# A convolution gate over 32 images: ScalarE sums earlier, the last ReLU comes later, and VectorE checks the peaks behind its third group

## The chip, the cores and the metric

The kernel runs on one core of a Trainium2 chip. The metric is the device time of one launch, in microseconds (us). The time of the kernel before is the median of three runs.

## The reference

The input `x` is 32 images of 512 channels with 56 x 56 pixels, float32; `W1` and `W3` are 512 x 512.

```python
def _gn(v, G=32, eps=1e-5):
    B_, C_, H_, W_ = v.shape
    g = v.reshape(B_, G, C_ // G, H_, W_)
    m = jnp.mean(g, axis=(2, 3, 4), keepdims=True)
    s = jnp.var(g, axis=(2, 3, 4), keepdims=True)
    return ((g - m) / jnp.sqrt(s + eps)).reshape(v.shape)

def _L0_conv_ref(x, W1, W3):
    x = jax.nn.relu(x)
    avg_region = jnp.mean(x, axis=(2, 3), keepdims=True)
    peak_region = jnp.max(x, axis=(2, 3), keepdims=True)
    x = jnp.where(peak_region - avg_region < 0.5, 0.0, x)
    cmax = jnp.max(x, axis=1, keepdims=True)
    cmean = jnp.mean(x, axis=1, keepdims=True)
    bb = 1.0 - jnp.exp(-jnp.abs(cmax - cmean))
    x = bb * x
    x_max = jnp.max(x, axis=(2, 3), keepdims=True)
    pooled = jnp.mean(x, axis=(2, 3))
    control1 = jax.nn.sigmoid(pooled @ W1.T)[:, :, None, None]
    control3 = jax.nn.relu(pooled @ W3.T)
    control3 = jnp.where(control3 < 1.0, 1.2, control3)[:, :, None, None]
    thres = control1 * control3 * x_max
    return jnp.where(x < thres, 0.0, x)

x = x + _L0_conv_ref(_gn(x), W1, W3)
```

## The kernel before, in words

An image is four tiles (t = 0 to 3) of 128 channels, one on each partition, by 3136 pixels. Three images are in SBUF at a time (`xs`). Tiles 0 and 1 are worked on in place; the ReLU of tiles 2 and 3 goes into `rs`, which is double buffered, so that their x stays. The program is one block for each engine, and in each block the order is written out by hand; semaphores tie them. All engines work on image s, on what is left of image s-1, and on the beginning of image s+1.

For image s+1, ScalarE (ACT) takes the sum of squares of each half tile (`square_half`, L433) and TensorE (PE) the sum of x (`sum_x`, L331). `row_means` (L443) and `group_stats` (L342, L345) turn them into group statistics, `copy_group` (L451) copies these, and GpSimd (POOL) makes `rstd` and `shift` of them in six small operations (`affine`, L761 to L771). ScalarE then does the ReLU with them (`relu`, L457), one instruction for a tile.

For image s, TensorE transposes 25 blocks of 128 pixels in 13 steps of two (`turn`, L288; the last step has one), and VectorE (DVE) takes the maximum over channels of each step (`block_max`, L632). There are two PSUM buffers, so that `turn(i)` waits for `block_max(i-2)`. The mean over channels comes from TensorE (L298, L306) by way of two copies of ScalarE (L462, L466). The pixels are cut into four groups g = 0 to 3 (768, 768, 768 and 832 pixels). For each group VectorE makes the difference (`differ`, L642), ScalarE turns it into the gate `bb` (`gate_values`, three small instructions, L471 to L475), TensorE spreads `bb` over the partitions (`spread`, L318), and VectorE multiplies each tile by it and takes the maximum (`gate`, L649). ScalarE sums the gated tiles (`pool_sum`, L482): for each tile one sum over groups 0 and 1 (j = 0, 1536 pixels), one over group 2 and one over group 3.

When all twelve sums of an image are there, TensorE multiplies them by the weights (`control_products`, L360), ScalarE copies the rows (`copy_control`, L486), TensorE turns them (L368), VectorE copies them (L659) and works out `thres` (L676), and then applies it in four long instructions (`keep_tile`, L680). In the next image's stretch GpSimd adds x to the tiles kept in `rs` (L788) and starts accumulating DMAs for the others (L779); SP issues the stores and the loads of image s+3.

`peaks`, `margins` and `find_fails` of VectorE (L583 to L593) look at the ReLU of image s+1: whether a channel has a peak over its mean in its first 96 pixels. TensorE counts the channels that have none (L352), `read_count` (L598) copies the count and `settle_channels` loads it into a register (L621) and branches: with a count of zero it only raises `r_final` (L626), which `turn(s+1, 0)` of TensorE waits for. These stand among the gates of groups 2 and 3 of image s.

The end of ScalarE's list for an image reads (L521 to L537):

```python
gate_values(s, 1)
relu(s + 1, RELU_ORDER[1])
relu(s + 1, RELU_ORDER[2])
gate_values(s, 2)
pool_sum(s, 0, 0)
relu(s + 1, RELU_ORDER[3])
gate_values(s, 3)
for t in range(1, T):
    pool_sum(s, 0, t)
```

Of the kernel before, what the change touches and what calls it, by code (L numbers as in the profile page):

```python
# [6 lines left out]
BF16 = mybir.dt.bfloat16  # L7
I32 = mybir.dt.int32
ALU = mybir.AluOpType
# [3 lines left out]
P = 128  # L13
# [32 lines left out]
def gated_sparsifier(nc, x, w1, w3, out):  # L46
# [23 lines left out]
    with ExitStack() as ctx:  # L70
# [12 lines left out]
        junk = sb("junk", [P, HALF], BF16)  # L83
# [15 lines left out]
        squares = sb("squares", [P, 2, T])  # L99
# [7 lines left out]
        mrs = sb("mrs", [P, T])  # L107
# [172 lines left out]
        def _(pe):  # L280
# [57 lines left out]
            def group_stats(s):  # L338
                pe.wait_ge(row_mean_ready, s + 1)
                if s > 1:  # L340
                    pe.wait_ge(logits_ready, s - 1)
                pe.matmul(ps_group[:, 0, :], group_pick[:, :], row_mean[:, :], start=True, stop=True)  # L342
                pe.wait_ge(squared, 2 * T * (s + 1))
                for h in range(2):
                    mm = pe.matmul(ps_group[:, 1, :], group_avg[:, :], squares[:, h, :], start=(h == 0),  # L345
                                   stop=(h == 1), skip_group_check=True)
                mm.then_inc(group_sums, 1)
# [77 lines left out]
        def _(act):  # L425
# [3 lines left out]
            def square_half(s, n, h):  # L429
                t = LOAD_ORDER[n]  # L430
                act.wait_ge(x_loaded[s % XR][t][h], 16 * (s // XR + 1))
                junk_step.wait()
                junk_step.step(act.activation(junk[:, :], half(x_tile(s, t), h), ACT.Square,  # L433
                                              scale=float(HW) ** -0.5, accum_out=squares[:, h, t:t + 1]))

            def square_tile(s, n):
                for h in range(2):
                    square_half(s, n, h)

            def row_means(s):  # L440
                act.wait_ge(sx_summed, s + 1)
                junk_step.wait()
                steps.step(act.activation(junk[:, 0:XCHUNK], ps_rowsum, ACT.Identity,  # L443
                                          scale=1.0 / (PER_GROUP * HW), accum_out=row_sum[:, :]))
# [48 lines left out]
            for n in range(T):  # L493
                square_tile(0, n)
# [6 lines left out]
            for s in range(B):  # L501
                has_next = s + 1 < B
                if has_next:
                    square_half(s + 1, 0, 0)
                if s > 0:
                    copy_control(s - 1)
                if has_next:
                    square_half(s + 1, 0, 1)
                if s > 0:
                    control_exp(s - 1)  # L510
                if has_next:
                    square_tile(s + 1, 1)
                copy_mean_rows(s)
                if has_next:
                    square_tile(s + 1, 2)
                copy_means(s)
                if has_next:
                    square_tile(s + 1, 3)
# [10 lines left out]
                pool_sum(s, 0, 0)  # L529
                if has_next:  # L530
                    relu(s + 1, RELU_ORDER[3])
                gate_values(s, 3)
                for t in range(1, T):
                    pool_sum(s, 0, t)
# [7 lines left out]
        def _(dve):  # L542
# [144 lines left out]
            for s in range(B):  # L687
# [62 lines left out]
        def _(pool):  # L750
# [8 lines left out]
            def affine(s):  # L759
# [50 lines left out]
```

## Time and profile before

| | |
|---|---|
| median of three runs | 1692.47 us (1690.44 to 1693.3) |
| the profiled execution | 1694.59 us |
| its span | 1692.8 us |
| TensorE, share busy | 75% |
| VectorE, share busy | 86% |
| ScalarE, share busy | 80% |
| GpSimd, share busy | 36% |
| mean granted clock of TensorE | 0.868 of full speed |

The span runs from the first to the last instruction of the core; the time of the execution has 1.8 us around it. A busy time is the union of an engine's instructions. The idle time before an instruction stands in brackets with what ended it. A granted clock of 1.0 is TensorE at 2.4 GHz, one of 0.5 is 1.2 GHz. A matmul's row is longer than the time until the next can start, since they are pipelined.

### The profile page before, as it was taken

The numbers are of one execution on the slowest core, as the hardware profiler recorded it, in microseconds if no ns is written. First come the engines' busy times: TensorE is split into PE (matmuls) and PEld (weight loads), VectorE is DVE, ScalarE is ACT, GpSimd is POOL, SyncE is SP. The second block draws the span as 40 slices with busy tenths as digits, with TensorE's granted clock in tenths as the row PEclk, the third lists the DMA queues.
The fourth block names the chain that finished last, engine by engine and source line by source line (L and its number), as shares of the span: only waits on it lengthen the run. The fifth ranks groups of instructions, "written<-read, shape, count | busy, mean of one in ns | idle before, by whom it ended". The sixth has DMA issues, their size and how long they took to land.

```text
span 1692.8 us, 26138 instructions
## 1 busy us (share of the span) xinstructions
PE 1266.6 (75%) x9888; PEld 883.0 (52%) x9888; DVE 1459.9 (86%) x2192; ACT 1355.9 (80%) x2177; POOL 610.5 (36%) x446
## 2 busy tenths in 40 slices
PE   3788777887777888777788877778877778877761
PEld 1555455555555555455555555555545555555550
DVE  2588889988889898888998888998888989888896
ACT  6788888788888788888878888888888888888821
POOL 0032334442344442244443243443233444224440
PEclk8988888998788998888898888899888899888885
DMA  9259999999999999999999999999999999999973
GB/s 394 112 127 318 340 355 311 291 314 303 338 350 324 287 316 301 339 343 341 299 303 307 316 343 346 299 309 313 311 342 351 318 299 316 292 340 342 302 228 152
DMA packets 93345, 517.64 MB, mean 306 GB/s; under 512 B 10272, under 2 KB 10272, under 8 KB 93216
## 3 DMA queue, kind: packets, MB, share of 16 engines
q1 hardware_dynamic: 75360, 416.38, 61.1%
q0 software_dynamic: 17856, 99.56, 30.1%
q8 instruction: 78, 1.28, 0.3%
q14 instruction: 51, 0.42, 0.1%
HBM read 310.38 MB, written 205.52 MB: 305 GB/s over the span
## 4 chain that ended last, share of the span: by engine, by line
PE 40%; POOL 28%; ACT 20%; DVE 7%; issue 3%; DMA 1%; DVEq 0%; SPq 0%; ACTq 0%
POOL xs L788 25%; PE ps_gate L331 11%; PE ps_gate L298 10%; PE ps_turn L288 8%; ACT rs L482 6%; ACT rs L457 6%; ACT xs L482 4%; PE ps_gate L318 3%; PE ps_gate L360 2%; PE ps_gate L368 2%; POOL rstd L767 2%; PE ps_gate L306 2%; DVE xs L649 2%; ACT junk L433 1%; DVE max_and_mean L632 1%
## 5 line engine op out<-in xcount | busy, mean ns | idle before, releaser
L632 DVE TENSOR_REDUCE max_and_mean<-ps_turn 128x2 f32<-128x1024 f32 x384 | 463.6, 1218 | 31.8 <-PE ps_turn L288 28.1
L288 PE MATMUL ps_turn<-ident,xs 128*128 128x128 f32 (+1 forms) x1600 | 359.6, 311 | 175.2 <-DVE max_and_mean L632 112.0
L788 POOL TENSOR_TENSOR xs<-xs,rs 128x1568 f32<-128x1568 f32 x124 | 433.3, 3531 | 1.8 <-DVE rs L680 1.8
L779 POOL DMA_DIRECT2D xs<-in_x x124 | 111.5, 968 | 889.4 <-DVE xs L680 796.9
L433 ACT ACTIVATE junk<-xs 128x1568 bf16<-128x1568 f32 x256 | 385.4, 1505 | 9.8 <-ACT junk L433 0.4
L318 PE MATMUL ps_gate<-ident,bb 128*128 128x128 f32 (+1 forms) x1600 | 272.2, 332 | 156.3 <-ACT bb L475 150.8
L288 PE MATMUL ps_turn<-ident,rs 128*128 128x128 f32 (+1 forms) x1600 | 345.7, 302 | 0.0
L318 PEld LDWEIGHTS ps_gate<-ident,bb 128*128 128x128 f32 (+1 forms) x1600 | 248.8, 239 | 175.9 <-DVE ymax_parts L649 163.7
L288 PEld LDWEIGHTS ps_turn<-ident,xs 128*128 128x128 f32 (+1 forms) x1600 | 209.0, 155 | 248.2 <-DVE max_and_mean L632 158.4
L649 DVE CUSTOM_DVE_ANT_0 xs<-xs,ps_gate 128x768 f32<-128x768 f32 (+1 forms) x256 | 243.1, 958 | 48.7 <-PE ps_gate L318 48.5
L457 ACT ACTIVATE xs<-xs,shift,rstd 128x3136 f32<-128x3136 f32 x64 | 192.0, 3001 | 86.0 <-POOL shift L771 80.8
L649 DVE CUSTOM_DVE_ANT_0 rs<-rs,ps_gate 128x768 f32<-128x768 f32 (+1 forms) x256 | 241.0, 960 | 7.2 <-issue 7.2
L457 ACT ACTIVATE rs<-xs,shift,rstd 128x3136 f32<-128x3136 f32 x64 | 192.1, 3001 | 60.5 <-POOL xs L788 60.5
L288 PEld LDWEIGHTS ps_turn<-ident,rs 128*128 128x128 f32 (+1 forms) x1600 | 229.6, 157 | 1.0
L680 DVE SCALAR_TENSOR_TENSOR rs<-rs,thres 128x3136 f32<-128x3136 f32 x64 | 222.3, 3477 | 0.0
L680 DVE SCALAR_TENSOR_TENSOR xs<-xs,thres 128x3136 f32<-128x3136 f32 x64 | 220.3, 3482 | 1.1
L331 PE MATMUL ps_gate<-xs,sel 128*32 128x448 f32 x1792 | 206.2, 544 | 12.2 <-DMA xs<-in_x 12.2
L482 ACT ACTIVATE xs<-xs 128x1536 f32<-128x1536 f32 (+2 forms) x192 | 203.1, 1058 | 1.2 <-DVE ymax_parts L649 1.2
L482 ACT ACTIVATE rs<-rs 128x1536 f32<-128x1536 f32 (+2 forms) x192 | 203.1, 1059 | 0.0
L331 PEld LDWEIGHTS ps_gate<-xs,sel 128*32 128x32 f32 x1792 | 62.7, 110 | 110.7 <-issue 110.1
L298 PE MATMUL ps_gate<-xs,chan_avg 128*32 128x512 f32 (+1 forms) x896 | 116.1, 543 | 0.0
L298 PE MATMUL ps_gate<-rs,chan_avg 128*32 128x512 f32 (+1 forms) x896 | 115.3, 539 | 0.0
(80 smaller groups left out, 955.7 us busy)
## 6 DMA issues: line engine op xcount, KB each, us to landing
xs<-in_x SPq DMA_DIRECT2D x260, 784.0 KB, 13.7
out<-xs SPq DMA_DIRECT2D x256, 784.0 KB, 8.2
xs<-in_x POOLq DMA_DIRECT2D x124, 784.0 KB, 10.9
rs<-in_L_conv_W SPq DMA_DIRECT2D x2, 1024.0 KB, 17.5
```

The lines of the kernel that those rows point to most:

```text
L288: mm = pe.transpose(ps_turn[0:w, n % 2, b - 2 * i, P * t:P * (t + 1)], r_tile(s, t)[:, P * b:P * b + w], ident[:, :])
L298: mm = pe.matmul(ps_mean_rows[32 * k:32 * k + 32, 0:w], chan_avg[:, 31 - j:63 - j], r_tile(s, t)[:, MEAN_ROW * j:MEAN_ROW * j + w], start= ...
L318: mm = pe.matmul(ps_gate[:, g % 2, first:first + w], bb[0:w, b:b + 1].to_broadcast([w, P]), ident[0:w, 0:w], start=True, stop=True)
L331: mm = pe.matmul(ps_rowsum[32 * k:32 * k + 32, :], sel[:, t, :], x_tile(s, t)[:, XCHUNK * c:XCHUNK * (c + 1)], start=(q < 4), stop=(q >= N ...
L433: junk_step.step(act.activation(junk[:, :], half(x_tile(s, t), h), ACT.Square, scale=float(HW) ** -0.5, accum_out=squares[:, h, t:t + 1]))
L457: act.activation(r_tile(s, t), x_tile(s, t), ACT.Relu, bias=shift[:, t:t + 1], scale=rstd[:, t:t + 1], accum_out=rsum[:, t:t + 1]).then_in ...
L482: act.activation(y, y, ACT.Identity, accum_out=pooled[:, t, j:j + 1]).then_inc(pooled_ready, 1)
L632: ins = dve.tensor_reduce(max_and_mean[:, 2 * i:2 * i + 2, 0], ps_turn[:, n % 2, :, :], AX.X, ALU.max)
L649: dve.tensor_tensor_reduce(out=y, in0=y, in1=ps_gate[:, g % 2, 0:n], scale=1.0, scalar=0.0, op0=ALU.mult, op1=ALU.max, accum_out=ymax_part ...
L680: dve.scalar_tensor_tensor(r, r, thres[:, t:t + 1], r, ALU.is_ge, ALU.mult).then_inc(kept, 1)
L779: pool.dma_start(half(x_tile(s - 1, t), h), dram_half(x_tiles, s - 1, t, h), accum_op=ALU.add).then_inc(x_added[(s - 1) % XR][t][h], 16)
L788: pool.tensor_tensor(o, o, half(r_tile(s - 1, t), h), ALU.add).then_inc(added, 1)
```

## The change

ScalarE: the sums of group 0 and 1 of tiles 0, 1 and 2 and the last gate values go ahead of the last ReLU; the sum of tile 3 comes behind it. The squares of all tiles but the first are taken in one instruction for a tile in place of two; the copy of the mean rows goes behind the third tile's squares and the copy of the means behind the fourth's. The unused output of the squares is FP8 and not BF16. VectorE: the fourth gate of group 2 goes ahead of `peaks`, and `settle_channels` directly behind `read_count`, with one gate of group 3 ahead of it where there were two. GpSimd: the sign of the row sum is turned on ScalarE, so that `shift` is one product and `affine` has five operations. TensorE's second product for the squares has one column in place of four.

```diff
-            def square_half(s, n, h):
+            def square(s, t, cols, part):
+                junk_step.wait()
+                junk_step.step(act.activation(junk[:, cols], x_tile(s, t)[:, cols], ACT.Square,
+                                              scale=float(HW) ** -0.5, accum_out=squares[:, part:part + 1],
+                                              saturate=False))
+
+            def square_half(s, h):
+                t = LOAD_ORDER[0]
+                act.wait_ge(x_loaded[s % XR][t][h], 16 * (s // XR + 1))
+                square(s, t, slice(HALF * h, HALF * (h + 1)), t if h == 0 else T)
+
+            def square_tile(s, n):
                 t = LOAD_ORDER[n]
-                act.wait_ge(x_loaded[s % XR][t][h], 16 * (s // XR + 1))
-                junk_step.wait()
-                junk_step.step(act.activation(junk[:, :], half(x_tile(s, t), h), ACT.Square,
-                                              scale=float(HW) ** -0.5, accum_out=squares[:, h, t:t + 1]))
-
-            def square_tile(s, n):
-                for h in range(2):
-                    square_half(s, n, h)
+                wait_loaded(act, s, t)
+                square(s, t, slice(0, HW), t)
...
                 if has_next:
                     square_tile(s + 1, 1)
+                    square_tile(s + 1, 2)
                 copy_mean_rows(s)
                 if has_next:
-                    square_tile(s + 1, 2)
+                    square_tile(s + 1, 3)
                 copy_means(s)
                 if has_next:
-                    square_tile(s + 1, 3)
                     row_means(s + 1)
...
                 gate_values(s, 2)
-                pool_sum(s, 0, 0)
+                for t in range(3):
+                    pool_sum(s, 0, t)
+                gate_values(s, 3)
                 if has_next:
                     relu(s + 1, RELU_ORDER[3])
-                gate_values(s, 3)
-                for t in range(1, T):
-                    pool_sum(s, 0, t)
+                pool_sum(s, 0, 3)
...
-                gate(s, 2, 0)
-                gate(s, 2, 1)
-                gate(s, 2, 2)
+                for t in range(T):
+                    gate(s, 2, t)
                 if nxt < B:
                     peaks(nxt)
-                gate(s, 2, 3)
-                if nxt < B:
                     margins(nxt)
                     find_fails(nxt)
                 gate(s, 3, 0)
                 if nxt < B:
                     read_count(nxt)
-                gate(s, 3, 1)
-                if nxt < B:
                     settle_channels(nxt)
-                gate(s, 3, 2)
-                gate(s, 3, 3)
+                for t in range(1, T):
+                    gate(s, 3, t)
                 top(s)
...
-                steps.step(pool.tensor_tensor(mrs[:, :], gst[:, 0, :], rstd[:, :], ALU.mult))
-                steps.wait()
-                pool.tensor_scalar(shift[:, :], mrs[:, :], -1.0, 1.0, ALU.mult, ALU.mult).then_inc(affine_ready, 1)
+                pool.tensor_tensor(shift[:, :], gst[:, 0, :], rstd[:, :], ALU.mult).then_inc(affine_ready, 1)
```

ScalarE, the end of the first image's list, before (`rs` is the ReLU of tiles 2 and 3, `pooled` the sums):

```order
25 L471 ACTIVATE absd<-diff 128x6
26 L473 ACTIVATE absd<-absd 128x6
27 L475 ACTIVATE bb<-absd,ones 128x6
28 L482 ACTIVATE xs,pooled<-xs 128x1536
29 L457 ACTIVATE rs,rsum<-xs,shift,rstd 128x3136
30 L471 ACTIVATE absd<-diff 128x7
31 L473 ACTIVATE absd<-absd 128x7
32 L475 ACTIVATE bb<-absd,ones 128x7
33 L482 ACTIVATE xs,pooled<-xs 128x1536
34 L482 ACTIVATE rs,pooled<-rs 128x1536 x2
```

The same place in the changed kernel (its lines have moved by six):

```order
26 L477 ACTIVATE absd<-diff 128x6
27 L479 ACTIVATE absd<-absd 128x6
28 L481 ACTIVATE bb<-absd,ones 128x6
29 L488 ACTIVATE xs,pooled<-xs 128x1536 x2
30 L488 ACTIVATE rs,pooled<-rs 128x1536
31 L477 ACTIVATE absd<-diff 128x7
32 L479 ACTIVATE absd<-absd 128x7
33 L481 ACTIVATE bb<-absd,ones 128x7
34 L463 ACTIVATE rs,rsum<-xs,shift,rstd 128x3136
35 L488 ACTIVATE rs,pooled<-rs 128x1536
```

Two sums and the three gate values have moved ahead of the ReLU.

VectorE, the gates of groups 2 and 3 of the first image, before (`ISA xs,ymax_parts` or `rs,ymax_parts` is a gate, `fails` the result of the check, `flag` the count):

```order
82 L583 TENSOR_REDUCE peak<-xs 128x2
83 L584 TENSOR_REDUCE peak<-rs 128x2
84 L649 ISA rs,ymax_parts<-rs,ps_gate 128x768
...
86 L588 SCALAR_TENSOR_TENSOR margin<-rsum,peak 128x4
87 L593 TENSOR_SCALAR fails<-margin 128x4
88 L649 ISA xs,ymax_parts<-xs,ps_gate 128x832
...
90 L598 CAST flag<-ps_gate 1x1
91 L649 ISA xs,ymax_parts<-xs,ps_gate 128x832
...
93 L621 TENSOR_LOAD flag
...
104 L649 ISA rs,ymax_parts<-rs,ps_gate 128x832
```

The same place in the changed kernel:

```order
82 L657 ISA rs,ymax_parts<-rs,ps_gate 128x768
...
84 L591 TENSOR_REDUCE peak<-xs 128x2
85 L592 TENSOR_REDUCE peak<-rs 128x2
86 L596 SCALAR_TENSOR_TENSOR margin<-rsum,peak 128x4
87 L601 TENSOR_SCALAR fails<-margin 128x4
88 L657 ISA xs,ymax_parts<-xs,ps_gate 128x832
...
90 L606 CAST flag<-ps_gate 1x1
91 L629 TENSOR_LOAD flag
...
102 L657 ISA xs,ymax_parts<-xs,ps_gate 128x832
...
104 L657 ISA rs,ymax_parts<-rs,ps_gate 128x832
```

The last gate of group 2 now stands ahead of the peaks, and the load of the flag has one gate less between itself and the count.

## Rows read from the trace of the kernel before

**Rows 1.** The page's first part: busy us, share of the span, instructions

```profile
PE 1266.6 (75%) x9888; PEld 883.0 (52%) x9888; DVE 1459.9 (86%) x2192; ACT 1355.9 (80%) x2177; POOL 610.5 (36%) x446
```

**Rows 2.** One line's instructions: the threshold of each image on VectorE

```profile
L676 DVE TENSOR_TENSOR thres<-control x32: 161/163/165, 100.3 to 1660.1; 128x4 f32<-128x4 f32 x32
```

**Rows 3.** Timeline of ScalarE, image A: start, us, instruction, idle before it

```profile
860.27 0.60 ACT L462 ACTIVATE rows<-ps_gate 128x512 f32<-128x512 f32 x1 [1.69 <-PE ps_gate L298]
...
883.30 1.47 ACT L482 ACTIVATE xs<-xs 128x1536 f32<-128x1536 f32 x1
...
886.59 3.00 ACT L457 ACTIVATE rs<-xs,shift,rstd 128x3136 f32<-128x3136 f32 x1 [1.72 <-POOL xs L788]
...
890.05 0.30 ACT L475 ACTIVATE bb<-absd,ones 128x7 f32<-128x7 f32 x1
...
901.48 1.49 ACT L433 ACTIVATE junk<-xs 128x1568 bf16<-128x1568 f32 x1
...
902.97 0.57 ACT L486 ACTIVATE rows<-ps_gate 128x512 f32<-128x512 f32 x1
```

**Rows 4.** Timeline of VectorE, image A

```profile
885.58 0.94 DVE L649 CUSTOM_DVE_ANT_0 rs<-rs,ps_gate 128x768 f32<-128x768 f32 x1
...
890.62 0.34 DVE L583 TENSOR_REDUCE peak<-xs 128x2 f32<-128x192 f32 x1
...
892.20 0.17 DVE L593 TENSOR_SCALAR fails<-margin 128x4 f32<-128x4 f32 x1
894.06 1.02 DVE L649 CUSTOM_DVE_ANT_0 xs<-xs,ps_gate 128x832 f32<-128x832 f32 x1 [1.69 <-PE ps_gate L318]
...
895.00 0.14 DVE L598 CAST flag<-ps_gate 1x1 int32<-1x1 f32 x1
...
896.25 1.02 DVE L649 CUSTOM_DVE_ANT_0 rs<-rs,ps_gate 128x832 f32<-128x832 f32 x1 [0.16 <-issue]
...
898.34 3.65 DVE L632 TENSOR_REDUCE max_and_mean<-ps_turn 128x2 f32<-128x1024 f32 x3
```

**Rows 5.** Timeline of TensorE, image A

```profile
890.50 3.52 PE L318 MATMUL ps_gate<-ident,bb 128*128 128x128 f32 x14 [4.83 <-ACT bb L475]
...
896.17 0.69 PE L288 MATMUL ps_turn<-ident,xs 128*128 128x128 f32 x2 [1.88 <-DVEq L626]
...
899.61 0.44 PE L288 MATMUL ps_turn<-ident,xs 128*128 128x128 f32 x2
...
900.63 2.02 PE L360 MATMUL ps_gate<-wt,pooled 128*3 128x512 f32 x16
```

**Rows 6.** Timeline of TensorE, the next image, B

```profile
949.39 0.69 PE L288 MATMUL ps_turn<-ident,xs 128*128 128x128 f32 x2 [0.70 <-DVE max_and_mean L632]
...
951.29 3.13 PE L360 MATMUL ps_gate<-wt,pooled 128*3 128x512 f32 x16
```

**Rows 7.** Timeline of TensorE, an early image, C

```profile
143.97 0.69 PE L288 MATMUL ps_turn<-ident,xs 128*128 128x128 f32 x2 [0.58 <-DVE max_and_mean L632]
...
145.40 1.90 PE L360 MATMUL ps_gate<-wt,pooled 128*3 128x512 f32 x16
```

**Rows 8.** Stretches, TensorE alone: us, busy, granted clock, DMA share, GB/s

```profile
900.60:902.70 2.10, 2.05 (x17) 1.00 1.01 424
...
951.20:954.50 3.30, 3.21 (x17) 0.60 1.01 420
```

**Rows 9.** Line L486: the product that its copy waited for (us, times)

```profile
  PE ps_gate L360: 17.3, 17
```

**Rows 10.** Line L621: the load of the flag, ns (min/median/max)

```profile
L621 DVEq TENSOR_LOAD <-flag x32: 302/308/851, 41.8 to 1598.6; - x32
```

**Rows 11.** Groups of instructions: busy, mean ns, idle before

```profile
L769 POOL TENSOR_TENSOR mrs<-gst,rstd 128x4 f32<-128x4 f32 x32 | 6.4, 201 | 2.5
```

**Rows 12.** Timeline of ScalarE, the first image's ReLU and the last image

```profile
28.02 3.00 ACT L457 ACTIVATE xs<-xs,shift,rstd 128x3136 f32<-128x3136 f32 x1 [5.22 <-DVE wt L577]
...
1643.78 0.21 ACT L471 ACTIVATE absd<-diff 128x7 f32<-128x7 f32 x1 [3.98 <-DVE diff L642]
```

More of the change, by code:

```diff
@@ L6 @@
 F32 = mybir.dt.float32
-BF16 = mybir.dt.bfloat16
+FP8 = mybir.dt.float8e4
 I32 = mybir.dt.int32
@@ L82, in gated_sparsifier @@
         wt = sb("wt", [P, 2, T, C])
-        junk = sb("junk", [P, HALF], BF16)
+        junk = sb("junk", [P, HW], FP8)
         rows = sb("rows", [P, C])
@@ L98, in gated_sparsifier @@
         half_neg = sb("half_neg", [P, T])
-        squares = sb("squares", [P, 2, T])
+        squares = sb("squares", [P, T + 1])
         row_sum = sb("row_sum", [P, 1])
@@ L106, in gated_sparsifier @@
         rstd = sb("rstd", [P, T])
-        mrs = sb("mrs", [P, T])
         shift = sb("shift", [P, T])
@@ L342, in group_stats @@
                 pe.matmul(ps_group[:, 0, :], group_pick[:, :], row_mean[:, :], start=True, stop=True)
-                pe.wait_ge(squared, 2 * T * (s + 1))
-                for h in range(2):
-                    mm = pe.matmul(ps_group[:, 1, :], group_avg[:, :], squares[:, h, :], start=(h == 0),
-                                   stop=(h == 1), skip_group_check=True)
-                mm.then_inc(group_sums, 1)
+                pe.wait_ge(squared, (T + 1) * (s + 1))
+                first = LOAD_ORDER[0]
+                pe.matmul(ps_group[:, 1, :], group_avg[:, :], squares[:, 0:T], start=True, stop=False,
+                          skip_group_check=True)
+                pe.matmul(ps_group[:, 1, first:first + 1], group_avg[:, :], squares[:, T:T + 1],
+                          start=False, stop=True, skip_group_check=True).then_inc(group_sums, 1)
             def count_fails(s):
@@ L427, in _ @@
             junk_step = Steps(act, squared)
-            def square_half(s, n, h):
-                t = LOAD_ORDER[n]
-                act.wait_ge(x_loaded[s % XR][t][h], 16 * (s // XR + 1))
-                junk_step.wait()
-                junk_step.step(act.activation(junk[:, :], half(x_tile(s, t), h), ACT.Square,
-                                              scale=float(HW) ** -0.5, accum_out=squares[:, h, t:t + 1]))
-            def square_tile(s, n):
-                for h in range(2):
-                    square_half(s, n, h)
+            def square(s, t, cols, part):
[8 more added lines that the diff above has]
+            def square_tile(s, n):
+                t = LOAD_ORDER[n]
+                wait_loaded(act, s, t)
+                square(s, t, slice(0, HW), t)
             def row_means(s):
@@ L443, in row_means @@
                 steps.step(act.activation(junk[:, 0:XCHUNK], ps_rowsum, ACT.Identity,
-                                          scale=1.0 / (PER_GROUP * HW), accum_out=row_sum[:, :]))
+                                          scale=-1.0 / (PER_GROUP * HW), accum_out=row_sum[:, :],
+                                          saturate=False))
                 steps.wait()
@@ L492, in _ @@
             act.wait_ge(consts_ready, 1)
-            for n in range(T):
+            for h in range(2):
+                square_half(0, h)
+            for n in range(1, T):
                 square_tile(0, n)
@@ L503, in _ @@
                 if has_next:
-                    square_half(s + 1, 0, 0)
+                    square_half(s + 1, 0)
                 if s > 0:
@@ L507, in _ @@
                 if has_next:
-                    square_half(s + 1, 0, 1)
+                    square_half(s + 1, 1)
                 if s > 0:
```

## The prediction

> **What bounds the kernel now.** The page first: no engine is full. VectorE is busy for 86%, ScalarE for 80%, TensorE for 75% [rows 1], so the bound is a ring of waits that closes once for each image. I take the thresholds as its clock: they stand 32 times between 100.3 and 1660.1 us [rows 2], 1559.8 / 31 = 50.32 us for an image. In the timelines image A (threshold at 905.65) took 49.85 us from the threshold before it and image B 51.5. The end of the ring is what to read. ScalarE's last sum ends at 901.5, a half square of 1.49 us follows, and the copy of the control rows starts at 902.97 [rows 3]; 2.7 us later there is a threshold. The copy also needs TensorE's control products, which stand behind three `turn` steps. The third of these waits for a PSUM buffer that VectorE frees behind its last gate. So ScalarE's sums race against VectorE's gates and TensorE's third turn. In 17 of 32 images the copy waits for TensorE [rows 9].
>
> What decides that race is TensorE's clock. In A turns 0 and 1 start at 896.17 at the low clock, turn 2 follows at 899.61 without a wait, the clock is up, and the products take 2.02 us at a granted 1.00 [rows 5, 8]. In B turn 2 comes 0.70 us after the end of turn 1; the clock stays low, turn 2 takes 1.90 us, and the products take 3.13 us at 0.60 [rows 6, 8]. In C the wait was 0.58 us and the clock rose in turn 2: 1.90 us [rows 7].
>
> **ScalarE's end.** Now: sum of tile 0 at 883.30, then 1.72 us idle until GpSimd frees the buffer of the ReLU at 886.59, the last gate values (bb) at 890.35 [rows 3]. Changed: the sum of tile 2 needs VectorE's third gate of group 1, done at 885.58 + 0.94 = 886.5 [rows 4]. It ends near 888.0; the gate values take 0.76 us (886.59 + 3.00 to 890.35), so bb is there at 888.8, **1.5 us earlier**. The ReLU starts at 888.7 without its idle time and ends at 891.8, **2.1 us later**. Now three sums of 1.47 us and eight shorter ones run from 890.26 to 901.5, so the eight take 6.8. Changed, one of 1.47 and the eight are left behind the ReLU: ScalarE's last sum ends at 900.0, 1.5 us earlier. By ScalarE alone the copy would start at 901.5 and an image take 48.4 us. That is the most that the change can give: 1.9 us x 30.
>
> **VectorE.** Its order up to the third gate of group 2 stays and ends at 890.62. The fourth gate takes it to 891.5, so `peaks` waits 0.3 us for the ReLU; `fails` ends near 892.9, where it ended at 892.37. Group 3's first gate waited until 894.06 for TensorE's `spread` [rows 4]. That one starts with bb, so 1.6 us earlier, and ends by 892.4 even at its present 3.52 us [rows 5]. The gate starts at 892.85, **1.2 us earlier**. Then comes the price: the flag's copy ends at 895.14 and the gate behind the branch starts at 896.25 [rows 4], 1.11 us for loading, testing and raising `r_final`. A gate of 0.94 us lay over this and left 0.16 us idle; now all of it shows, **0.95 us in each image**. So VectorE ends group 3 only 1.2 - 0.95 = 0.3 us earlier, and the first of the block maxima, which now starts at 898.34, at 898.05.
>
> The load of the flag is 0.31 us in the median and 0.85 at worst [rows 10]. By the Trainium skill ("DMA: Bandwidth & Descriptors", section on latency and other measured facts) such a load has a floor near 0.6 us; the rows stand at half of that. By the page 0.3 us more would show and VectorE would gain nothing.
>
> **TensorE.** `r_final` comes 1.2 us earlier, so turns 0 and 1 start at 894.95. Both ran at the low clock in A: 3.44 us from the first to turn 2 [rows 5]; they end near 898.6. Turn 2 needs the first block maximum: 898.05 + 1.22 + 0.05 = 899.3. So **a wait of 0.7 us appears between turn 1 and turn 2 in every image**, because the flag now stops VectorE and not TensorE. By sequencing: from `r_final` VectorE needs three gates, the maximum of maxima and one block maximum, 4.4 us, where it needed two gates and 3.4.
>
> From here two outcomes. *Clock low*, as in B: turn 2 is 1.90, the products 3.13: 899.3 + 1.9 + 3.1 = 904.3, the copy at 904.4 against 902.97 in A. An image takes 49.85 + 1.4 = 51.2. *Clock up*, as in A: 899.3 + 1.0 + 2.0 = 902.3, the copy at 902.4, an image 49.3.
>
> I take the low clock. A closer estimate of the wait, from A's rows: turn 2 starts 2.09 us (896.25 to 898.34, two gates and the maximum of maxima) + 0.95 (a third gate) + 1.22 + 0.05 after the first gate behind the branch, which starts 0.08 after turn 0: 4.39 us. Turns 0 and 1 take 3.44 us and 0.2 for the tail of the row (0.69, where the next can start after 0.49): 3.64. The wait is 0.75 us, on B's side (0.70) and not on C's (0.58). In A and its like nothing was idle there. And ahead of turn 0 TensorE idles as now: `spread` is over by 892.4 and the next turn starts at 894.95, so turns 0 and 1 run low again.
>
> **What is hidden.** The squares as one instruction save ScalarE some 0.3 us for each of three tiles (two halves take 3.4 us from start to start, one ReLU of the size 3.1). But the copy of the mean rows, which ScalarE reached 1.69 us before TensorE had them [rows 3], now stands behind 3.1 us more of squares, and comes 1.4 us later than it could. Cover: TensorE does half of `sum_x` between the mean rows and the products that read the copy, and the end of `sum_x`, not ScalarE, then sets the row sums. Without that cover it costs 0 to 1.4 us. FP8 output: the nearest rows are these ACTIVATEs, BF16 at 1568 elements and float32 at 3136, both near 1 ns for an element; I take nothing, with 0.3 us of a tile as the bound. One operation less in `affine` is 0.20 + 0.09 = 0.29 us [rows 11]; the ReLU and GpSimd's additions start that much earlier, but the ring now goes over VectorE, so it hides. Whole tiles want both halves loaded earlier than now, while stores and loads follow GpSimd and hardly move. ScalarE's rows above wait for no load; how much reserve they had no row says, so it is a rival.
>
> **Ends.** The first image's last square ends 1.5 us later; behind it ScalarE waits 5.22 us for the weights [rows 12], whose transposes stand behind the statistics: 0 to 1.4, I take 0.7. The last image has no ReLU: two sums go into the 3.98 us of idle time [rows 12], up to 2.9 us less; I take 2.5. Together -1.8 us.
>
> **Sum.** 30 images x (51.2 - 50.33) = +26.1; -1.8; +24.3. The profiled execution goes from 1694.6 to 1718.9; it was 2.1 over the median, so the median goes to **1717 us**, +1.4%. For the sign, 0.2% (3.4 us) is about what a measurement of this kernel tells from no change.
>
> **Rivals.**
> 1. *The clock rises in turn 2.* Then 49.3 in most images and, where turn 2 itself is still low, near 50: I take 49.5 in the mean. 30 x (49.5 - 50.33) - 1.8 = -26.7: 1666 us. For it: C, where 0.58 us of waiting did no harm, and the wait is uncertain by 0.1 us; all longer waits of TensorE get shorter (4.83 to 3.3). The Trainium skill ("TensorE: Matmul & The Clock Gate", section "HAM oscillation") blames long idle gaps inside each tile for a clock that falls again and again; by that rule this change would keep it up and the rival holds. Its next section has short idles doing the same, which B agrees with. 28%.
> 2. *Mixed:* some images low, some high, as now, in other proportion: 1689 to 1696. The single images' times shift against the clock's changes, which is what mixes them today. 7%.
> 3. *Loads or the mean copy come late:* the reserve of the last half tiles is used up and ScalarE waits 0.5 us in each image on top of the forecast (30 x 0.5 = 15): up to 1732. 5%.
> 4. *The edit does not change the ring:* the ReLU waits elsewhere, peaks wait with it, and the 0.95 us eats all: 1692 +- 3. 4%.
>
> The forecast itself holds 56%. Its own range is 1709 to 1723 us. With two likely cases of opposite sign the range must reach over both: 1663 to 1722.
>
> **What would show it.** Thresholds 51.2 us apart, with hardly any spread; the last ReLU without idle time ahead; bb of group 3 ahead of it; VectorE idle about 1.1 us "issue" ahead of the second gate of group 3; TensorE's turn 2 with about 0.7 us of idle time ahead in nearly all images; products at 3.1 us and a granted clock near 0.6. I am wrong if the products are mostly 2.0 us: then rival 1. If the 1.1 us does not show, the ring closes over ScalarE at 48.4 and the time falls below 1640.

## The result and the profile after

| | before | changed |
|---|---|---|
| median (four runs each) | 1692.39 us | 1715.09 us (1714.79 to 1715.55) |
| ratio, with its 95% interval | | 1.0136 (1.0118 to 1.0153) |
| span of the profiled execution | 1692.8 us | 1713.0 us |
| mean granted clock of TensorE | 0.868 | 0.823 |
| control products over 2.6 us, in the thirty images between the first 31 thresholds | 4 | 29 |

The changed kernel is 1.4% slower. ScalarE has less to do than before and VectorE as much; only TensorE's busy time has grown, by 63 us, with the same 9888 matmuls [rows 1]. The page's first part:

```profile
PE 1329.3 (78%) x9888; PEld 906.8 (53%) x9888; DVE 1461.2 (85%) x2192; ACT 1333.1 (78%) x1985; POOL 603.8 (35%) x414
```

The threshold's line, which is the clock of the ring, and two thresholds of VectorE's timeline, which enclose the image shown below:

```profile
L684 DVE TENSOR_TENSOR thres<-control x32: 161/163/166, 99.4 to 1680.4; 128x4 f32<-128x4 f32 x32
...
714.37 0.17 DVE L684 TENSOR_TENSOR thres<-control 128x4 f32<-128x4 f32 x1
...
765.57 0.16 DVE L684 TENSOR_TENSOR thres<-control 128x4 f32<-128x4 f32 x1
```

This image takes 51.20 us. Of the first thirty, 29 take 51.10 to 51.50 and one 49.89 (mean 51.18); before, they went from 49.84 to 51.61 (mean 50.33). The last one takes 45.64 (49.87).

ScalarE in this image:

```profile
747.16 0.30 ACT L481 ACTIVATE bb<-absd,ones 128x7 f32<-128x7 f32 x1
747.37 2.99 ACT L463 ACTIVATE rs<-xs,shift,rstd 128x3136 f32<-128x3136 f32 x1
...
757.76 0.88 ACT L488 ACTIVATE rs<-rs 128x832 f32<-128x832 f32 x1
...
758.64 1.49 ACT L431 ACTIVATE junk<-xs 128x1568 fp8e4<-128x1568 f32 x1
...
762.87 0.60 ACT L492 ACTIVATE rows<-ps_gate 128x512 f32<-128x512 f32 x1 [2.64 <-PE ps_gate L360]
```

The ReLU follows the gate values without a pause, and the last sum ends 1.4 us earlier after the threshold than in image A [rows 3]. But ScalarE does not reap that: it stands idle for 2.64 us before the copy of the control rows, where it was busy up to the copy in A. VectorE:

```profile
750.48 0.35 DVE L591 TENSOR_REDUCE peak<-xs 128x2 f32<-128x192 f32 x1 [0.34 <-ACT rs L463]
...
751.32 0.17 DVE L601 TENSOR_SCALAR fails<-margin 128x4 f32<-128x4 f32 x1
751.40 1.01 DVE L657 CUSTOM_DVE_ANT_0 xs<-xs,ps_gate 128x832 f32<-128x832 f32 x1
...
752.34 0.14 DVE L606 CAST flag<-ps_gate 1x1 int32<-1x1 f32 x1
753.60 1.02 DVE L657 CUSTOM_DVE_ANT_0 xs<-xs,ps_gate 128x832 f32<-128x832 f32 x1 [1.12 <-issue]
```

The 1.12 us of "issue" is the load of the flag, the branch and the raising of `r_final`, with nothing left over them. In [rows 4] 0.16 showed. TensorE, and the stretch of its products:

```profile
753.53 0.69 PE L287 MATMUL ps_turn<-ident,xs 128*128 128x128 f32 x2 [1.65 <-DVEq L634]
...
757.90 0.69 PE L287 MATMUL ps_turn<-ident,xs 128*128 128x128 f32 x2 [0.70 <-DVE max_and_mean L640]
...
759.80 2.99 PE L360 MATMUL ps_gate<-wt,pooled 128*3 128x512 f32 x16
```

```profile
759.70:762.70 3.00, 3.00 (x17) 0.61 1.03 431
```

Turn 2 stands 0.70 us behind turn 1 and takes 1.90 us, and the products take 2.99 us at a granted 0.61: this is the turn 2 and the products of B [rows 6, 8], now in nearly every image. Turn 0 is not B's: its matmuls have rows of 0.69 us here, at a granted clock of 0.50, and in B the granted clock was 1.00 at turn 0. The one image of the thirty with fast products (threshold at 1584.83) has the same wait:

```profile
1629.03 0.44 PE L287 MATMUL ps_turn<-ident,xs 128*128 128x128 f32 x2 [0.70 <-DVE max_and_mean L640]
...
1630.05 1.90 PE L360 MATMUL ps_gate<-wt,pooled 128*3 128x512 f32 x16
```

Its turn 0 starts 39.8 us after the threshold and not 39.2, and the clock comes up just as turn 2 starts. Over the whole run, the copy's own line has:

```profile
  PE ps_gate L360: 82.0, 32
```

It waits for the products in all 32 images, 82.0 us together, where it was 17 images and 17.3 us [rows 9].

The places of the prediction against this image, in us after the threshold at the image's beginning (for the prediction, its times less A's threshold at 855.80):

| | predicted | measured |
|---|---|---|
| gate values of group 3 end | 33.0 | 33.09 |
| last ReLU starts | 32.9 | 33.00 |
| `fails` ends | 37.1 | 37.12 |
| first gate of group 3 starts | 37.05 | 37.03 |
| turn 0 starts | 39.15 | 39.16 |
| turn 2 starts | 43.5 | 43.53 |
| last sum ends | 44.2 | 44.27 |
| copy of the control rows starts | 48.6 | 48.50 |
| next threshold | 51.2 | 51.20 |

### The profile page after: what moved, and what is told of

Read it like the earlier page. It is cut to its first block, busy times and chain, and to the rows that moved or that the text cites. A ratio compares the mean times of both kernels' runs of the same rounds, so it can differ in the third digit from the quotient of the medians.

```text
span 1713.0 us, 25818 instructions
## 1 busy us (share of the span) xinstructions
PE 1329.3 (78%) x9888; PEld 906.8 (53%) x9888; DVE 1461.2 (85%) x2192; ACT 1333.1 (78%) x1985; POOL 603.8 (35%) x414
## 4 chain that ended last, share of the span: by engine, by line
PE 43%; DVE 38%; ACT 12%; issue 5%; DVEq 1%; DMA 1%; SPq 0%; ACTq 0%
DVE max_and_mean L640 14%; PE ps_gate L330 11%; DVE xs L657 10%; PE ps_gate L297 10%; PE ps_turn L287 9%; DVE rs L657 8%; ACT rs L463 6%; PE ps_gate L360 5%; ACT rs L488 3%; PE ps_gate L317 3%; PE ps_gate L368 2%; PE ps_gate L305 2%; ACT rows L492 1%; DVEq L629 1%; DMA xs<-in_x 1%
## 5 line engine op out<-in xcount | busy, mean ns | idle before, releaser
L287 PE MATMUL ps_turn<-ident,xs 128*128 128x128 f32 (+1 forms) x1600 | 375.0, 322 | 184.3 <-DVE max_and_mean L640 127.1
L431 ACT ACTIVATE junk<-xs 128x3136 fp8e4<-128x3136 f32 (+1 forms) x160 | 366.0, 2288 | 8.1 <-DMA xs<-in_x 3.3
L287 PE MATMUL ps_turn<-ident,rs 128*128 128x128 f32 (+1 forms) x1600 | 360.9, 313 | 0.0
L287 PEld LDWEIGHTS ps_turn<-ident,xs 128*128 128x128 f32 (+1 forms) x1600 | 215.8, 160 | 267.6 <-DVE max_and_mean L640 187.3
L317 PE MATMUL ps_gate<-ident,bb 128*128 128x128 f32 (+1 forms) x1600 | 276.0, 335 | 80.3 <-DVE ymax_parts L657 65.2
L317 PEld LDWEIGHTS ps_gate<-ident,bb 128*128 128x128 f32 (+1 forms) x1600 | 253.2, 242 | 101.2 <-DVE ymax_parts L657 88.7
L287 PEld LDWEIGHTS ps_turn<-ident,rs 128*128 128x128 f32 (+1 forms) x1600 | 239.7, 163 | 2.2
```

Of the source, the lines that this page charges most:

```text
L287: mm = pe.transpose(ps_turn[0:w, n % 2, b - 2 * i, P * t:P * (t + 1)], r_tile(s, t)[:, P * b:P * b + w], ident[:, :])
L317: mm = pe.matmul(ps_gate[:, g % 2, first:first + w], bb[0:w, b:b + 1].to_broadcast([w, P]), ident[0:w, 0:w], start=True, stop=True)
L431: junk_step.step(act.activation(junk[:, cols], x_tile(s, t)[:, cols], ACT.Square, scale=float(HW) ** -0.5, accum_out=squares[:, part:part ...
```

## The experiments

The claims to be tested: (a) the place of `settle_channels` alone decides the sign; (b) what it costs comes less from VectorE's 0.95 us than from the clock, through the idle time between turns 1 and 2; (c) the rest of the change is a gain. The ratios are against the kernel before, run again beside each group of experiments (medians of 1691.5 to 1692.3 us). The images are the thirty between the first 31 thresholds.

| kernel | median us | ratio (95%) | mean image us | their products over 2.6 us, of 30 |
|---|---|---|---|---|
| changed | 1715.09 | 1.0136 (1.0118 to 1.0153) | 51.18 | 29 |
| 1 settle back | 1653.62 | 0.9768 (0.9752 to 0.9784) | 49.26 | 1 |
| 2 three matmuls in the wait | 1666.64 | 0.9854 (0.9838 to 0.9871) | 49.56 | 0 |
| 3 settle alone | 1721.64 | 1.0176 (1.0159 to 1.0193) | 51.17 | 8 |
| 4 squares, copies, affine alone | 1695.36 | 1.0032 (1.0016 to 1.0047) | 50.34 | 10 |
| 5 settle back, squares in halves | 1648.25 | 0.9737 (0.9716 to 0.9758) | 49.01 | 1 |
| 6 one matmul in the wait | 1668.28 | 0.9857 (0.9835 to 0.9878) | 49.57 | 0 |
| 7 before, with three matmuls | 1718.61 | 1.0155 (1.0134 to 1.0175) | 51.20 | 0 |
| 8 three matmuls elsewhere | 1718.35 | 1.0152 (1.0126 to 1.0177) | 51.14 | 29 |
| 9 ScalarE's end alone | 1667.41 | 0.9856 (0.9839 to 0.9873) | 49.57 | 0 |
| 10 as 5, copy first | 1698.21 | 1.0035 (1.0022 to 1.0048) | 50.55 | 0 |

### 1. The flag's load goes back behind a second gate

```diff
                 if nxt < B:
                     read_count(nxt)
+                gate(s, 3, 1)
+                if nxt < B:
                     settle_channels(nxt)
-                for t in range(1, T):
+                for t in range(2, T):
                     gate(s, 3, t)
```

> The changed kernel, with the load of the flag (settle_channels) put back behind the second gate of group 3, as it stood before the change. Theory 1 (the 1.1 us between the flag's copy and the next gate, now uncovered on VectorE, opens a wait between TensorE's turns 1 and 2, in which its clock stays low through turn 2 and the control products): VectorE ends group 3 about 0.95 us earlier, turn 2 follows turn 1 with no wait, the products take about 2.0 us, an image takes 48.4 to 48.9 us, and the time is 1630 to 1650 us. Rival (the later last ReLU and the gates ahead of the peaks are what costs, the flag does not matter): the time stays within 5 us of 1715.

One gate of 0.94 us changes its place against the flag's load, and the kernel goes from 1715.09 to 1653.62 us: 61 us, 2.0 for each image, twice what the 0.95 us of VectorE could be worth. The four runs lie between 1649.8 and 1658.1 us. VectorE and TensorE in one image:

```profile
1222.84 0.14 DVE L606 CAST flag<-ps_gate 1x1 int32<-1x1 f32 x1
1222.91 1.00 DVE L657 CUSTOM_DVE_ANT_0 xs<-xs,ps_gate 128x832 f32<-128x832 f32 x1
...
1224.09 1.02 DVE L657 CUSTOM_DVE_ANT_0 rs<-rs,ps_gate 128x832 f32<-128x832 f32 x1 [0.17 <-issue]
```

```profile
1227.45 0.44 PE L287 MATMUL ps_turn<-ident,xs 128*128 128x128 f32 x2
...
1228.48 1.90 PE L360 MATMUL ps_gate<-wt,pooled 128*3 128x512 f32 x16
```

The gate covers the load again, turn 2 follows turn 1 without idle time, and the products take 1.90 us. (a) holds. The time came 4 us above the expected range of 1630 to 1650. In the shorter images ScalarE now waits for loads. The waits of ScalarE's squares (us, times, longest):

```profile
ACT junk L431 <- DMA xs<-in_x: 41.6, 54, 2.5
```

In the changed kernel this wait was 3.3 us in 4 places: rival 3's reserve is there at 51.2 us for an image and gone at 49. That the loads make up the whole 4 us is not shown.

### 2, 6 and 8. The wait stays, and TensorE is kept at work in it

```diff
                 turn(s, 0)
                 turn(s, 1)
+                if s > 0:
+                    for _ in range(3):
+                        pe.matmul(ps_gate[:, 0, GMAX:GMAX + P], ident[:, :], ident[:, :], start=True, stop=True,
+                                  skip_group_check=True)
                 turn(s, 2)
```

The result of these matmuls is read by nobody. VectorE and ScalarE are left as changed, so that the 1.12 us still shows.

> The changed kernel, with three needless matmuls (128 columns, into PSUM columns that nothing reads then) on TensorE between turns 1 and 2 of every image but the first; VectorE and ScalarE as in the changed kernel. Theory 1: the 0.75 us wait is filled with work, turn 2 starts within 0.1 us of where it did, but the clock comes up in it; products 2.0 us, an image 49.3 to 49.8 us, 1660 to 1680 us. Rival (turn 2 is simply late behind VectorE, and the clock would be low there with or without the wait): 1712 to 1722 us, products still 3 us.

```profile
787.12 0.44 PE L287 MATMUL ps_turn<-ident,xs 128*128 128x128 f32 x2 [0.21 <-DVE max_and_mean L644]
...
788.14 1.90 PE L360 MATMUL ps_gate<-wt,pooled 128*3 128x512 f32 x16
```

1666.64 us: 48 us off the changed kernel by work that computes nothing. The idle time is down to 0.21 us and the products to 1.90. VectorE's 1.12 us is still there, so most of the 61 us of experiment 1 did not come from it directly but from what the idle time did to TensorE's clock. Against experiment 1, 13 us are left for all that the uncovered load costs in another way, and the two kernels differ in their load waits too. With one matmul in place of three:

> The changed kernel with one needless matmul between turns 1 and 2 in place of three. Theory 1: it takes 0.25 us off the 0.75 us in which TensorE is idle, 0.5 us are left, which is less than the 0.58 us of an image of the kernel before in which the clock rose: 1662 to 1675 us, as with three. Rival (only a gap filled wholly helps): 1705 to 1718 us.

```profile
737.63 0.69 PE L287 MATMUL ps_turn<-ident,xs 128*128 128x128 f32 x2 [0.28 <-DVE max_and_mean L644]
738.11 0.64 PE L287 MATMUL ps_turn<-ident,rs 128*128 128x128 f32 x2
738.54 0.47 PE L287 MATMUL ps_turn<-ident,xs 128*128 128x128 f32 x2
738.84 0.38 PE L287 MATMUL ps_turn<-ident,rs 128*128 128x128 f32 x2
739.15 1.90 PE L360 MATMUL ps_gate<-wt,pooled 128*3 128x512 f32 x16
```

1668.28 us, and no image has slow products. In this one the clock is still low in the added matmul, 0.28 us of idle time is left, and the clock rises within turn 2 (a matmul's row goes from 0.64 to 0.38 us); 16 of the 30 images are like it. In the other 14 the clock is up before turn 1 is through, and as turn 1 is then over sooner, 0.41 to 0.67 us is left idle. Experiment 2 has both kinds too, with nothing left idle or 0.10 to 0.39 us. The control for both, three matmuls in another place, ahead of `spread` of group 3 (`if g == 3:`, into an unused part of the other PSUM buffer):

> The changed kernel with three needless matmuls too, but in TensorE's wait for the last gate values, ahead of the spread of group 3, and none between turns 1 and 2. Theory 1: the idle time between turns 1 and 2 stays at 0.75 us and the clock low in it: 1710 to 1720 us. Rival (any added work in an idle stretch of TensorE brings its clock back): 1660 to 1690 us.

```profile
811.41 0.69 PE L287 MATMUL ps_turn<-ident,xs 128*128 128x128 f32 x2 [0.70 <-DVE max_and_mean L644]
...
813.31 3.01 PE L364 MATMUL ps_gate<-wt,pooled 128*3 128x512 f32 x16
```

1718.35 us: the same work, no gain. The idle time ahead of turn 2 stays at 0.70 and the products at 3.01. These three matmuls run 32.3 us after the threshold, those of experiment 2 start at 42.5 or 42.9. It is the place that counts, not three matmuls more in the image. (b) holds in the changed kernel.

### 3. The flag's load alone, in the kernel before

```diff
                 gate(s, 3, 0)
                 if nxt < B:
                     read_count(nxt)
-                gate(s, 3, 1)
-                if nxt < B:
                     settle_channels(nxt)
+                gate(s, 3, 1)
```

> The kernel before, with one edit: settle_channels directly behind read_count, so that one gate of group 3 stands ahead of it and not two. Theory 1: VectorE ends group 3 about 0.95 us later than before the change, turn 2 waits 0.7 us and starts 1 us later, the products are at the low clock: an image 52 to 52.6 us, 1740 to 1760 us. Rival (the load of the flag was never on the path, TensorE gets r_final at the same time): 1687 to 1698 us.

The direction is right (+29 us) and the size is not: 1721.64 us is 18 us under the expected range. The thresholds are 51.17 us apart in the mean, but two kinds of image take turns: 14 of the 30 have products of 2.43 to 2.65 us and take 51.7 to 52.1 us, and the others have products of 1.90 and take 50.4 to 51.0. (The table's count of 8 is of those over 2.6 us.) One image of each kind on TensorE:

```profile
658.84 0.44 PE L288 MATMUL ps_turn<-ident,xs 128*128 128x128 f32 x2 [0.75 <-DVE max_and_mean L632]
...
659.86 1.90 PE L360 MATMUL ps_gate<-wt,pooled 128*3 128x512 f32 x16
...
709.10 0.69 PE L288 MATMUL ps_turn<-ident,xs 128*128 128x128 f32 x2 [1.58 <-DVE max_and_mean L632]
...
711.00 2.62 PE L360 MATMUL ps_gate<-wt,pooled 128*3 128x512 f32 x16
```

The first row speaks against going by the wait alone: the same 0.75 us of idle time as was forecast, and the clock is up nevertheless. The length of this one wait does not settle the clock. Here turn 0 starts 40.4 us after the threshold (654.46 less 614.06), 1.2 us later than in the changed kernel, and the clock was up in the last matmuls of turn 1, before the wait. In the second image turn 0 itself found the clock up, so that turns 0 and 1 were through sooner and 1.58 us of idle time followed; after it the clock was low.

### 4 and 9. The two other halves of the change alone

Experiment 4 is the changed kernel with the old end of ScalarE's list and the old order of VectorE: it keeps the squares in whole tiles with FP8 output, the later copies and the shorter `affine`. ScalarE's part of the edit:

```diff
-                for t in range(3):
-                    pool_sum(s, 0, t)
-                gate_values(s, 3)
+                pool_sum(s, 0, 0)
                 if has_next:
                     relu(s + 1, RELU_ORDER[3])
-                pool_sum(s, 0, 3)
+                gate_values(s, 3)
+                for t in range(1, T):
+                    pool_sum(s, 0, t)
```

> The changed kernel with ScalarE's end of an image and VectorE's order as before the change: what is left of the change are the squares of whole tiles, the later copies of means, FP8 junk and the shorter affine. Theory 1 (these are hidden but for 0.29 us of affine, since the last ReLU still waits for GpSimd): the last ReLU starts 0.29 us earlier, an image takes 50.0 to 50.4 us, 1682 to 1694 us. Rival (the later copy of the mean rows or the whole-tile loads cost): 1697 to 1720 us, with TensorE's turn_means or VectorE's first differ waiting in every image.

1695.36 us, 0.3% over before, and 1 us over the expected range; neither wait of the rival came. The last ReLU starts 0.29 us earlier after the threshold (30.49 against 30.79), as the operation taken out of `affine` promised, and the shortest images take 49.55 us, where before they took 49.84. But 10 of 30 images have slow products, not 4, and take 51.20 to 51.39. Parts that save work on two engines give nothing here; that this is so because the images' times move against the clock's changes fits the ten images but is not tested.

Experiment 9 is the kernel before with the reverse of the diff above, and nothing else:

> The kernel before with ScalarE's new end alone (three sums and the last gate values ahead of the last ReLU); peaks and the load of the flag where they stood, squares and affine as before. Theory 1: the last ReLU ends 2.1 us later, so VectorE, which has the peaks ahead of the fourth gate of group 2, waits 1.2 us for it, and its first gate of group 3 starts 0.4 us earlier than before, not 1.2; the flag's load stays covered, so no wait opens between turns 1 and 2: VectorE's group 3 ends near 42.0 us after the threshold (e5_halves 41.2, before 42.4), an image takes 49.2 to 50 us, 1660 to 1682 us. Rival (the place of the peaks is no matter, since spread of group 3 ends later than they do): 1645 to 1655 us, as e5_halves.

1667.41 us, as expected: two more sums and the last gate values ahead of the last ReLU are worth 25 us by themselves. The price that was expected shows under the line of the peaks:

```profile
  ACT rs L457: 49.8, 32
```

Less the 12.1 us of the first image, that is 1.2 us in each for the later ReLU. Part of it reaches the gates: the first gate of group 3 starts 37.8 us after the threshold, 0.5 us earlier than before (38.3), where in the changed kernel it starts at 37.0. With the fourth gate of group 2 ahead of the peaks the changed kernel waits only 0.34 us there. That step was not run alone; experiment 5 below, which has it together with ScalarE's end, FP8 and the shorter `affine`, is 19 us faster than experiment 9. (c) holds for ScalarE's end, is likely for the place of the peaks, and fails for the squares, the copies and `affine` together, which are worth nothing here.

### 7. The three matmuls in the kernel before

The edit of experiment 2, in the kernel before.

> The kernel before with the three needless matmuls between turns 1 and 2. Theory 1: images of 51.4 to 51.6 us like B, where 0.70 us of waiting kept the clock low, go; where there was no wait turn 2 starts 0.4 to 0.7 us later, and some images get longer: 1680 to 1698 us. Rival (needless work only costs): 1700 to 1715 us.

```profile
758.29 1.49 PE L395 MATMUL ps_gate<-ident 128*128 128x128 f32 x6
759.57 0.64 PE L288 MATMUL ps_turn<-ident,xs 128*128 128x128 f32 x2
...
760.94 1.90 PE L360 MATMUL ps_gate<-wt,pooled 128*3 128x512 f32 x16
```

A clear miss: 1718.61 us where 1680 to 1698 was expected, and over the rival's range too. In the kernel before most images have no idle time between turns 1 and 2, and there the three matmuls at the low clock (1.49 us for their row) push turn 2 back: it starts 45.1 to 45.7 us after the threshold, where before it was 43.6 to 43.9 in nearly all images. All products take 1.90 us, and every image takes 51.09 to 51.46. So 51.2 us comes about without a single slow product as well. A filler, then, is a cure for an idle time that is there; where none is, it delays turn 2 by 1.3 us and makes an image 0.9 us longer (51.20 against 50.33).

### 5 and 10. Toward a better kernel

Experiment 5 is experiment 1 with the squares in halves again and the copies of the mean rows and means in their old places. ScalarE's end, the place of the peaks, FP8 and the short `affine` stay.

```diff
                 if has_next:
                     square_tile(s + 1, 1)
-                    square_tile(s + 1, 2)
                 copy_mean_rows(s)
                 if has_next:
-                    square_tile(s + 1, 3)
+                    square_tile(s + 1, 2)
                 copy_means(s)
                 if has_next:
+                    square_tile(s + 1, 3)
                     row_means(s + 1)
```

> e1_settle_back with the squares in half tiles again, and the two copies of means where they stood before the change (the shorter affine, ScalarE's new end and VectorE's new place of the peaks stay). In e1_settle_back ScalarE waited 41.6 us, 54 times, for loads ahead of its squares, and images took 48.5 to 50 us, not 48.4. Theory 2 (a square of a whole tile starts only when both halves are there, and wants the second half some 3 to 4 us earlier than before): the waits for loads fall below 15 us and the time to 1630 to 1645 us. Rival (at this pace the loads themselves are late, whatever the squares are cut into): 1648 to 1660 us, with the same total of waits for loads.

```profile
ACT junk L432 <- DMA xs<-in_x: 2.9, 10, 0.5
...
ACT rows L487 <- PE ps_gate L359: 14.6, 15, 3.0
```

1648.25 us, 2.6% under the kernel before and the shortest of all here, though only 5 us under experiment 1, whose runs spread over 8 us. The waits for loads fall from 41.6 to 2.9 us: a half tile can be squared when it has landed, a whole one needs both halves. The expected range of 1630 to 1645 was missed by 3 us, and the number lies in the rival's; but the rival had the waits for loads unchanged, and they are gone. The second row shows what is left: 15 times the copy still waits for TensorE. The two edits (halves, places of the copies) were not tried apart. In experiment 10 the copy of the control rows goes ahead of the first half square:

```diff
-                if has_next:
-                    square_half(s + 1, 0, 0)
                 if s > 0:
                     copy_control(s - 1)
                 if has_next:
+                    square_half(s + 1, 0, 0)
                     square_half(s + 1, 0, 1)
```

> e5_halves with the copy of the control rows ahead of the first half square on ScalarE. In e5_halves the fastest images (48.4 us) have that copy right behind the half square, 0.25 us after TensorE's products; in the others it waits for the products, which are later. Expected if TensorE's third turn behind VectorE is now what closes the ring: 1640 to 1650 us, at most 0.3 us less for each image in which ScalarE was last. Rival (ScalarE's copy is late in all images): 1605 to 1625 us.

```profile
DVE den L670 <- ACT exp_neg L491: 45.8, 30, 1.5
```

1698.21 us, far over both expected ranges. The copy itself now has no square ahead, but the edit left both half squares between it and the exponential that follows in the same chain, and VectorE waits 1.5 us for that in each of 30 images. It is an oversight of the edit: the half square ahead of the copy lies in time that ScalarE has, the one behind it does not. So this run does not tell what closes the ring in experiment 5.

## Why the prediction was right

**Sum.** Predicted 1717 us, measured 1715.09, in a range of 1663 to 1722; the forecast had 56%. The terms: 30 images of 51.18 us where 51.2 was taken, so 30 x (51.18 - 50.33) = +25.5. The ends came out lower. The first threshold came at 99.4 us and not 100.3, -0.9 where +0.7 was taken; the first image's statistics were 0.65 us later, but its later part is shorter. The last image took 45.64 us, -4.2 where -2.5 was taken: the two sums took the full 2.9 us out of the idle time of [rows 12], and VectorE's differences for group 3 came another 1.2 us earlier after the threshold (32.06 against 33.31), since it no longer waited for the turns in that stretch, 0.93 and 0.28 us before. The clock was low there for a part of the last image before (mean granted 0.76 from 14 to 25 us after the threshold, 0.96 after the change), so those 1.2 us were luck. Together -5.1 and not -1.8: the profiled execution took 1714.79 us, 4 us under the forecast 1718.9. The median is only 2 us under, because 2.1 us were taken off for a profiled execution above its median, and after the change it was 0.3 us below.

**"ScalarE's end"**: right, within 0.1 us, and a gain by itself (experiment 9, -25 us). The lowest image, 48.4 by ScalarE alone, is reached by the shortest images of experiments 1 and 5 (48.45 and 48.39); their means stay at 49.3 and 49.0. In the first ScalarE waits 41.6 us for loads and in 13 places for TensorE's products, in the second 2.9 us and in 15 places. So the prediction's "below 1640" if the 1.1 us does not show was too low: 1648 to 1654.

**"VectorE"**: right. `peaks` waits 0.34 us (0.3 predicted) and the flag shows 1.12 (1.11). Its load has the same median as before (305 ns, against 308 in [rows 10]), so the figure near 0.6 us that the Trainium skill ("DMA: Bandwidth & Descriptors", section on latency and other measured facts) gives for such a load was not met in either kernel, and its 0.3 us more did not appear.

**"TensorE"**: right, and this was the step that decided. The wait was predicted at 0.7 to 0.75 us and is 0.70; the products were taken as in B, 3.13 us, and take 2.99. The choice of the low clock for all images is what the runs test hardest. Experiments 2 and 6 show that rival 1 was one matmul away: with one or three of them in the wait the clock is up before the products in every image, and the mean image is 49.57 and 49.56, where rival 1 had 49.5.

That the choice came out was in part luck. The reason given, that the wait is like B's (0.70) and not like C's (0.58), describes the kernel before: nine of its images wait 0.55 to 0.77 us there, the five of up to 0.60 with the clock rising in turn 2, the four from 0.62 on with it low. But in all nine TensorE's clock was up at turn 0 (granted 0.95 to 1.00) and fell as turn 1 began, before the wait. The changed kernel has turns 0 and 1 at 0.50 throughout and then the wait, which no image before had. One of its own images has 0.70 us and the clock up after it, and in experiment 3 every second image has turn 0 at 0.50, a wait of 0.71 to 0.87 us, and the clock up. So the size of the wait was rightly derived, and that it decides the clock in this kernel is shown by experiments 2, 6 and 8; the likeness to B did not show it.

The gap rule of the Trainium skill ("TensorE: Matmul & The Clock Gate", "HAM oscillation") was weighed there. The part on long gaps would have given rival 1, and did not come true: the idle time ahead of `spread` of group 3 shrank from 4.83 us (A) to 2.09 and that ahead of turn 0 from 1.88 to 1.65, and yet the mean granted clock went from 0.868 to 0.823. It did not fall more often (52 times in the thirty images, 56 before), but stayed low for longer. The next section of that page of the Trainium skill, on short idles, fits experiments 2 and 6, where the 0.70 us was filled and the products went from 2.99 to 1.90 us; the 0.70 us with the clock up and experiment 3 show that here a short idle alone does not decide.

**"What is hidden"**: the copy of the mean rows came 0.9 us later (not 1.4), and the group statistics at the same 14.01 us after the threshold, so `sum_x` covered it. A whole tile's squares take 2.81 us, where the ReLU's row, from which they were taken, has 3.00: 0.2 us less for each of three tiles, inside the bound of 0.3, and hidden. Experiment 4 shows the group together at +3 us, not 0, with ten slow images for four; that hidden work moved the images against the clock's changes is likely and not tested. Rival 3, the loads, did not come, at 51.2 us; in experiment 1 it did.

**What stays open.** Why the images of the changed kernel and of experiment 7 all last 51.20 us, one with slow products and one without, is argued only: in both the clock's changes fall at the same point of each image, where in the kernel before they drift from image to image, and in both the products end 48.4 us after the threshold in most images, in one after a slow turn and slow products, in the other after a turn that came 1.6 us later. What else than the wait ahead of turn 2 decides the clock, in experiment 3 and in the one fast image of the changed kernel, was not separated.

## What to carry to other kernels

A branch on a loaded value cost VectorE 1.12 us here, so it wants a long instruction of the same engine issued just ahead of it; before moving either, ask which instruction covers it now and which engine will wait if none does. A wait of 0.70 us on TensorE cost more than twice its length in the work behind it: turn 2 and the products took 4.8 us in place of 3.0 (experiment 2). So read the granted clock of the stretch behind every wait that an edit opens, on the engine that has the wait and not on the one that was edited. And take a change of several parts apart: here one part was worth 25 us, another lost more than that, and their sum was read as one verdict.

## What the runs showed of the hardware

- One 128x128 float32 matmul whose result is not used, in a wait of 0.70 us, made a kernel of 1715.09 us one of 1668.28. Three such matmuls 10 us earlier in the image did not help (1718.35), and three in the same place of a kernel without the wait cost 1.6% (1718.61).
- The parts do not add up. ScalarE's end -25.0, the flag's load +29.2, the squares and `affine` +3.0 give +7 us; the whole change is +22.7. The place of the peaks, which was not run alone, is not in this sum.
- The clock can be in step with the loop. In the changed kernel TensorE's granted clock goes from full to half 27.0 to 27.8 us after each threshold; in 22 of the thirty images it is up again for some microseconds from 30.6 to 31.2 on; and in 29 it comes back for the end at 47.5 to 48.3 us. In the kernel before, that last rise comes anywhere from 43.1 to 48.3 us.
- Squares of 128x3136 float32 with FP8 output take 2.81 us and the ReLU of the same shape, with scale and bias for each partition, 3.00; a half tile's squares take 1.51 in FP8 (experiment 5) as in BF16 (1.51), with 0.19 for the sum's read behind each.
